# The tail of a four-layer kernel: normalization reordered, images in two places, logits in pairs

### What is the reference?

```python
t = t + _L2_attn_ref(_ln_t(t), ...)
t = t + _L2_ffn_ref(_ln_t(t), ...)     # tail, routed layer f = 0
t = t + _L3_attn_ref(_ln_t(t), ...)    # tail, attend
t = t + _L3_ffn_ref(_ln_t(t), ...)     # tail, routed layer f = 1

def _ln_t(v, eps=1e-5):                # over the 128 channels
    m = jnp.mean(v, axis=-1, keepdims=True)
    s = jnp.var(v, axis=-1, keepdims=True)
    return (v - m) / jnp.sqrt(s + eps)

def _L2_ffn_ref(x, gate_w, gate_b, weight1, weight2):   # 64 experts, K = 8
    logits = jnp.einsum('bsd,ed->bse', x, gate_w) + gate_b
    probs = jax.nn.softmax(logits, axis=1)
    vals, idx = jax.lax.top_k(probs.transpose(0, 2, 1), K)
    ...   # each expert pools its 8 tokens, a two-layer gelu network makes one vector of them,
    ...   # and that vector, weighted by the same probabilities, is added to the 8 tokens

def _L3_attn_ref(inputs, Wq, bq, Wk, bk, Wv, bv):
    q = inputs @ Wq + bq
    k = inputs @ Wk + bk
    v = inputs @ Wv + bv
    return q * jnp.sum(k * v, axis=1, keepdims=True)
```

### What was edited?

In the normalization VectorE now multiplies a chunk two chunks behind the subtraction, where it was one. The first four normalizations have no barrier between them; their images are loaded in chunks alternately into `xT` and the place of the logits (`Y`), each chunk with its own semaphore, and the wait for the tail's weights comes after them. Later images are loaded whole, alternately into `xT` and a free stretch of the arena, while the experts or the scatter before them run; stores are waited for only where their place is loaded again, or at the end of a layer. The logits of two images are computed as two products into the two halves of the partitions of PSUM, and ScalarE copies both with one instruction.

```diff
         x_kept = sem("image_kept_in_dram", False)
+        x_tail = [[sem(f"image_for_tail{u}_{c}", False) for c in range(NCH)] for u in range(2)]
+        x_whole = sem("image_for_scatter", False)
         x_back = [sem(f"image_back{c}", False) for c in range(NCH)]
...
 
-        def ln_pe(e, q, src):
+        def ln_pe(e, q, src, follows=False, landed=None):
             def mu(c):
-                if c >= 2:
+                if landed:
+                    landed(e, c)
+                if c >= 2 or follows:
                     e.wait_ge(l_c, of(q, c - 2, NCH))
                 e.matmul(ps[:, c % 2, :], mean128[:, :].to_broadcast([P, P]), src(c), start=True, stop=True).then_inc(l_mu, 1)
 
             def var(c):
                 e.wait_ge(l_sq, of(q, c, NCH))
-                if c >= 2:
+                if c >= 2 or follows:
                     e.wait_ge(l_rs, of(q, 2 * (c - 2), 2 * NCH))
...
 
-        def ln_act(e, q, dst):
+        def ln_act(e, q, dst, follows=False):
             for i in range(NCH + 1):
                 if i < NCH:
                     e.wait_ge(l_c, of(q, i, NCH))
-                    if i >= 2:
+                    if i >= 2 or follows:
                         e.wait_ge(l_var, of(q, i - 2, NCH))
                     e.activation(tmp[:, i % 2, :], dst(i), ACT.Square).then_inc(l_sq, 1)
                 if i >= 1:
                     c = i - 1
                     e.wait_ge(l_var, of(q, c, NCH))
-                    if c >= 2:
+                    if c >= 2 or follows:
                         e.wait_ge(l_n, of(q, c - 2, NCH))
                     e.activation(rstds[:, 2 + c % 2, :], ps[:, 2 + c % 2, :], ACT.Ln, bias=eps[:, 0:1]).then_inc(l_rs, 1)
                     e.wait_ge(l_rs, of(q, 2 * c, 2 * NCH))
                     e.activation(rstds[:, c % 2, :], rstds[:, 2 + c % 2, :], ACT.Exp, scale=-0.5).then_inc(l_rs, 1)
 
         def ln_dve(e, q, src, dst):
-            for i in range(NCH + 1):
+            for i in range(NCH + 2):
                 if i < NCH:
                     e.wait_ge(l_mu, of(q, i, NCH))
                     e.tensor_tensor(dst(i), src(i), ps[:, i % 2, :], ALU.subtract).then_inc(l_c, 1)
-                if i >= 1:
-                    c = i - 1
+                if i >= 2:
+                    c = i - 2
                     e.wait_ge(l_rs, of(q, 2 * c + 1, 2 * NCH))
...
         logit = Y
+        spare_x = arena[:, starts["a"]:starts["a"] + L]
+
+        def first_x(b):
+
+            return xT[:, :] if b % 2 == 0 else Y[:, 0, :]
+
+        def later_x(b):
+
+            return xT[:, :] if b % 2 == 0 else spare_x
+
+        def first_landed(b):
+
+            return lambda e, c: e.wait_ge(x_tail[b % 2][c], 16 * (b // 2 + 1))
+
         work = xT[:, :]
...
         class PeTail:
-            def norm(s, e, q, b):
-                ln_pe(e, q, cols(xT))
+            def norm(s, e, q, b, first=False):
+                if first:
+                    ln_pe(e, q, cols(first_x(b)), b > 0, first_landed(b))
+                else:
+                    ln_pe(e, q, cols(later_x(b)))
 
             def logits(s, e, f):
-                for b in range(B):
+                for p in range((B + 1) // 2):
                     for c in range(NCH):
-                        i = (f * B + b) * NCH + c
+                        i = (f * ((B + 1) // 2) + p) * NCH + c
                         e.wait_ge(lg_rdy, val(i) - 2)
-                        e.matmul(ps[E64 * (b % 2):E64 * (b % 2) + E64, c % 2, :], moe[f]["gw"], cols(img(b))(c),
-                                 start=True, stop=True).then_inc(lg_ps, 1)
+                        for b in range(2 * p, min(2 * p + 2, B)):
+                            a = E64 * (b % 2)
+                            m = e.matmul(ps[a:a + E64, c % 2, :], moe[f]["gw"], cols(img(b))(c), start=True, stop=True)
+                        m.then_inc(lg_ps, 1)
 
...
         class ActTail:
-            def norm(s, e, q, b):
-                ln_act(e, q, cols(img(b)))
+            def norm(s, e, q, b, first=False):
+                ln_act(e, q, cols(img(b)), first and b > 0)
 
             def logits(s, e, f):
-                for b in range(B):
+                for p in range((B + 1) // 2):
+                    n = rows(p)
                     for c in range(NCH):
-                        i = (f * B + b) * NCH + c
-                        a = E64 * (b % 2)
-                        e.wait_ge(lg_ps, val(i))
-                        e.activation(logit[a:a + E64, b // 2, c * T:c * T + T], ps[a:a + E64, c % 2, :], ACT.Identity,
-                                     bias=moe[f]["gb"][a:a + E64, :]).then_inc(lg_rdy, 1)
+                        e.wait_ge(lg_ps, val((f * ((B + 1) // 2) + p) * NCH + c))
+                        e.activation(logit[0:n, p, c * T:c * T + T], ps[0:n, c % 2, :], ACT.Identity,
+                                     bias=moe[f]["gb"][0:n, :]).then_inc(lg_rdy, 1)
 
...
         class DveTail:
-            def norm(s, e, q, b):
-                ln_dve(e, q, cols(xT), cols(img(b)))
+            def norm(s, e, q, b, first=False):
+                ln_dve(e, q, cols((first_x if first else later_x)(b)), cols(img(b)))
 
...
                 for c in range(NCH):
-                    x = cols(xT)(c)
+                    x = cols(later_x(b))(c)
                     e.wait_ge(f_ps2, val((f * B + b) * NCH + c))
...
                     e.wait_ge(q_out, val(b * NCH + c))
-                    x = cols(xT)(c)
+                    x = cols(later_x(b))(c)
                     e.tensor_tensor(x, x, tmp[:, c % 2, :], ALU.add).then_inc(q_add, 1)
 
...
...
             for b in range(B):
-                load("x", b)
-                end()
-                x.norm(e, B + b, b)
-                end()
+                load("first", b)
+                x.norm(e, B + b, b, True)
+            load("wait", 0)
+            end()
             for f in range(2):
...
                 end()
+                load("image", f * B)
                 x.outputs(e, f)
+                load("landed", f * B)
                 end()
                 for b in range(B):
-                    load("x", b)
-                    end()
+                    if b + 1 < B:
+                        load("image", f * B + b + 1)
                     x.scatter(e, f, b)
+                    if f == 1 and b + 1 < B:
+                        load("landed", f * B + b + 1)
                     end()
...
                         x.norm(e, 2 * B + 2 * b + 1, b)
+                        if b + 1 < B:
+                            load("landed", b + 1)
                         end()
                     else:
                         store(out, b)
-                        end()
+                load("stored", f)
+            end()
 
...
 
-            loads = [B * 16]
-
             def load(what, b):
...
                             e.dma_start(w[name], t[f"{name}_{m}"]).then_inc(s_w, 16)
+                elif what == "first":
+                    if b >= 2:
+                        e.wait_ge(l_n, of(B + b - 2, NCH - 1, NCH))
+                    for c in range(NCH):
+                        e.dma_start(first_x(b)[:, c * T:c * T + T], res[b, :, c * T:c * T + T]).then_inc(x_tail[b % 2][c], 16)
+                elif what == "wait":
                     e.wait_ge(s_w, 16 * (N_WEIGHTS + 12))
+                elif what == "image":
+                    if b % B >= 2 or b >= B:
+                        e.wait_ge(s_store, B * 16 + 16 * (b - 1 if b % B else b))
+                    e.dma_start(later_x(b % B), res[b % B]).then_inc(x_whole, 16)
+                elif what == "landed":
+                    e.wait_ge(x_whole, 16 * b + 16)
                 else:
-                    e.dma_start(xT[:], res[b]).then_inc(s_x, 16)
-                    loads[0] += 16
-                    e.wait_ge(s_x, loads[0])
-
-            stored = [B * 16]
+                    e.wait_ge(s_store, B * 16 + 16 * (b + 1) * B)
 
             def store(dst, b):
-                e.dma_start(dst[b], xT[:]).then_inc(s_store, 16)
-                stored[0] += 16
-                e.wait_ge(s_store, stored[0])
+                e.dma_start(dst[b], later_x(b)).then_inc(s_store, 16)
 
```

### Where does the old version spend its time?

How to read it: one execution, slowest core, us unless ns; L and a number is a source line. 1 busy time by engine, 2 the same in 40 slices (tenths; PEclk the granted TensorE clock), 3 DMA queues, 4 the chain that set the end, 5 groups by cost and what they waited for, 6 DMA issues and landing times. The chain is left out here.

```text
span 18633.9 us, 706423 instructions
## 1 busy us (share of the span) xinstructions
PE 15035.1 (81%) x316868; PEld 8046.1 (43%) x316868; DVE 12315.6 (66%) x13376; ACT 13878.3 (74%) x23431; POOL 11188.6 (60%) x5861
## 2 busy tenths in 40 slices
PE   8888988777888888777888898777788898877566
PEld 4554554223554554323554455322455455422233
DVE  8997997105997999202998899510799799810232
ACT  5776886996775887897776688799577588799632
POOL 7995997003995999000998799400599599800000
PEclk9999999888999999888999999988999999988887
DMA  1221221001221222000221222100122122200023
GB/s 54 60 62 51 72 73 51 1 1 34 61 62 46 73 73 72 6 1 10 61 62 54 60 72 74 33 1 1 48 62 62 48 73 73 59 1 1 24 99 117
DMA packets 486136, 908.54 MB, mean 49 GB/s; under 512 B 86896, under 2 KB 93696, under 8 KB 478992
## 3 DMA queue, kind: packets, MB, share of 16 engines
q1 hardware_dynamic: 483088, 863.20, 15.5%
HBM read 656.29 MB, written 38.80 MB: 37 GB/s over the span
## 5 line engine op out<-in xcount | busy, mean ns | idle before, releaser
L709 POOL TENSOR_TENSOR arena<-xT,arena 128x1024 f32<-128x1024 f32 x4096 | 9721.1, 2472 | 99.7 <-DVE xT L607 90.1
L607 DVE TENSOR_TENSOR_SCAN xT<-arena,ps 128x512 f32<-128x512 f32 x7168 | 8617.5, 1263 | 271.7 <-ACT arena L527 83.2
L527 ACT ACTIVATE arena<-arena,na 128x512 f32<-128x512 f32 x8192 | 5781.3, 718 | 2413.1 <-DVE xT L607 2313.2
L381 PEld LDWEIGHTS ps<-arena 64*64 64x64 f32 x262144 | 4379.2, 138 | 3956.1 <-DVE xT L607 2431.4
L381 PE MATMUL ps<-arena 64*64 64x64 f32 x262144 | 4949.8, 225 | 1065.7 <-DVE xT L607 999.1
L403 PE MATMUL ps<-arena,pair 128*64 128x512 f32 x16384 | 4348.9, 629 | 236.5 <-POOL arena L709 231.7
L1205 ACT ACTIVATE arena<-V,arena 128x1536 f32<-128x1536 f32 (+42 forms) x3072 | 4099.9, 1428 | 80.4 <-PE ps L1167 79.6
L1167 PE MATMUL ps<-arena,w2pick 128*32 128x512 f32 (+3 forms) x18432 | 2361.9, 655 | 1215.8 <-ACT arena L1195 747.2
L1230 DVE COPY arena<-ps 128x512 f32<-128x512 f32 (+2 forms) x576 | 356.5, 644 | 3602.2 <-PE ps L1143 3602.2
L1255 POOL TENSOR_SCALAR_AFFINE_SELECT arena<-arena 128x128 f32<-128x128 f32 x128 | 37.4, 292 | 4482.9 <-ACT arena L1195 4482.9
L1167 PEld LDWEIGHTS ps<-arena,w2pick 128*32 128x32 f32 x18432 | 586.2, 123 | 2796.1 <-issue 1214.2
(11 more groups left out here) (210 smaller groups left out, 10189.6 us busy)
## 6 DMA issues: line engine op xcount, KB each, us to landing
arena<-c_rows_dram SPq DMA_DIRECT2D x4096, 128.0 KB, 2.9
arena<-arena SPq DMA_DIRECT2D x640, 256.0 KB
arena<-in_u_dram SPq DMA_DIRECT2D x64, 1024.0 KB, 7.4
residual_dram<-xT SPq DMA_DIRECT2D x12, 2048.0 KB, 6.3
xT<-residual_dram SPq DMA_DIRECT2D x12, 2048.0 KB, 7.9
xT<-in_xT_dram SPq DMA_DIRECT2D x4, 2048.0 KB, 8.0
xT<-in_xT_dram SPq DMA_DIRECT2D x32, 256.0 KB, 5.1
xT<-residual_dram SPq DMA_DIRECT2D x32, 256.0 KB, 4.5
```

The source lines that it names most:

```text
L381: m = e.matmul(b[HP * x:HP * x + HP, u, at:at + HP], duT[HP * r:HP * r + HP, it % 2, j, g * HP:g * HP + HP], D[HP * r:HP * r + HP, 2 * q + ...
L527: e.activation(decay[:, j % NA, :], turned(d) if st.turn_b else d, ACT.Exp, scale=w["na"][:, st.kw, g, q:q + 1]).then_inc(a_ready, 1)
L607: e.tensor_tensor_scan(H[:, 2 * (i % NHS) + h, :], decay[:, j % NA, :], b_pair(i)[:, h, :], first, ALU.mult, ALU.add).then_inc(scan_done, 1)
L709: e.tensor_tensor(G[:, 2 * (i % NGS):2 * (i % NGS) + 2, :], H[:, 2 * (i % NHS):2 * (i % NHS) + 2, :], c.to_broadcast([P, 2, T]), ALU.mult) ...
```

### How fast was the old version?

| | |
|---|---|
| median of three runs (lowest to highest) | 18626.63 us (18598.25 to 18627.37) |
| profiled execution: time, span | 18635.63 us, 18633.9 us |
| busy share of the span: PE, DVE, ACT, POOL | 81%, 66%, 74%, 60% |
| store of the last residual, before the tail's first instruction | starts at 17463.95 us of the span |
| the tail's share of PE in the last two of 40 slices | 6 tenths each |
| DVE, ACT in the last two slices | 3 and 2 tenths, 3 and 2 tenths |
| POOL in the last two slices | 0 |

### What was predicted before the run?

The prediction took one chunk's whole chain as the normalization's limit, then ScalarE, with barriers and exposed loads in the tail. Gains of 67 + 62 + 30 + 28 + 52 = 239 us gave 18,388 us, range 18,350 to 18,435.

### Did it help?

New time over old: 0.9845, so faster.

The changed kernel takes 18331.62 us (median of 4 runs, 18316.22 to 18351.16) against 18626.14 us (median of 4, 18598.25 to 18627.37): a ratio of 0.9845, with a 95% interval of 0.983 to 0.9861, or 294.5 us less. The forecast was 18,388 us with a range down to 18,350, so the kernel became faster as forecast and by more than the range allowed.

What follows compares the result with a forecast made beforehand.

Steps and rivals of the forecast that it cites:

- The change acts only in the tail: Only the last 1,160 us or so gain; the 17,464 us ahead of them stay unchanged.
- 239 us: Forecast gain in the tail: 67 + 62 + 30 + 28 + 52 us.
- What sets the pace of the normalization: Tail normalizations: one chunk's whole chain, near 3.2 us, is the period; with the change ScalarE's, about 1.9 us.
- The feared loss: Rival: TensorE at low clock limits normalizations to 3.5 us a chunk; with halves not overlapping, about 18,510 us; no separate chance.
- The size of that step: Normalizations in the tail: about 1.9 us a chunk, some 19.5 us an image, 8 us less; eight later ones 62 us.
- the phase of the first four normalizations: Start of the tail: without loads and barriers between them about 80 us, 67 us less.
- All later loads hidden: Routed layers: four exposed loads of 7.87 us in the first saved, 30 us; the last stretch keeps no load.
- its 70 us for the end of the second layer: Last stretch of 122.6 us: four scatters of 14.00 us, one store of 6.24 us and barriers remain, 52 us less.
- Halves of TensorE overlap: Logits, both layers: two products on halves overlap, 16 pairs need about 17 us, 14 less each, 28 in all.
- 62 + 30: Images of the first routed layer: 62 us from eight later normalizations, 30 us from four exposed loads.

### Why was the prediction right in its direction and too small?

The main cause of the measured 294.5 us is the order of the product in the normalization: alone on the kernel before it takes the time from 18623.2 to 18484.1 us, 139 us. The images' places, early loads and missing barriers alone are worth 103.6 us, and putting the logits of the kernel after back to one image at a time costs 31.8 us.

**"The change acts only in the tail": wrong, and this is the step that put the time below the range of 18,350 to 18,435 us.** The helper that was reordered is also called by the attention in the main loop, the kernel's long first part, once for each of four images. There the eight products of an image span 12.2 us where they spanned 20.7 us, 8.5 us less. With only these four normalizations put back to the old order the kernel took 18362.2 us, inside the range, against 18331.6 us: the term that the prediction put at nothing is worth 30.6 us. Its 239 us with 4 x 8.5 = 34 us more would have been 18,354 us, inside the range too.

In the two profiled executions the main loop shortened by more, 61.7 us: 43.8 us in its four attentions and 17.9 us elsewhere. Over six profiled executions, one of each of six kernels, the four attentions together took 4990.7 to 5003.9 us with the old order and 4960.1 to 4967.6 us with the new one, 33 us between the means. The rest of the loop took 12,445 to 12,460 us with the old order and 12,442 to 12,467 us with the new one, so there the order shows no gain. The two longest of these six, 12,460 and 12,467 us, are the two kernels with the old loads and barriers; that something else in the changed program shortened the rest of the loop a little is not ruled out.

**What sets the pace of the normalization: right, with one correction.** The prediction had one chunk's whole chain as the period. The trace of before has a loop of 3.22 us a chunk through VectorE and ScalarE, and TensorE was not the limit; but the loop joins the square of one chunk to the logarithm of the chunk before it, and the products on TensorE are not in it. With VectorE's product two chunks behind the subtraction, the loop reaches over two chunks and ScalarE is the pace. The feared loss, TensorE at its low clock through the normalizations, did not come: its granted clock is 1.00 in the steady ones and 0.89 in one that follows a scatter. (The time given for that rival, about 18,510 us, counts a normalization as unchanged; at its 3.5 us a chunk against 3.22 us before, twelve of them would add 27 us and make it about 18,540 us.)

**The size of that step: too small.** I had taken 1.9 us a chunk from ScalarE's busy time, and 8 us less an image (for eight images 62 us, where 8 x 8 is 64). The period is 1.76 us, though the three instructions last 0.61 + 0.67 + 0.63 = 1.91 us, because the logarithm starts 0.52 us after the square and the next square 0.54 us after the exponential: 0.09 us of overlap each time. Page "ScalarE: Activation LUTs" of the Trainium skill, section "What ACT_TABLE_LOAD costs", says that back-to-back activations overlap by about 93 ns; the trace agrees for these two pairs, and shows no such overlap between the logarithm and the exponential that waits for it. So the second normalization of an image in the first routed layer went from 27.5 to 18.2 us on the chain of waits, 9.3 us, and not 8, and the phase of the first four normalizations lost 75.4 us where 67 were forecast.

**All later loads hidden: wrong for two of eight.** The prediction counted four hidden loads in the first routed layer, and its 70 us for the end of the second layer (four scatters, one store, barriers) hold no load. The first image of each layer is loaded behind the barrier that ends the experts, not while they run, with only a short output stage beside it: 7.81 and 7.65 us stay on the chain of waits. Thus the scatters and stores of the second layer lost 45.3 us and not the forecast 52; about 3 us of that difference are that the forecast started from a stretch of 122.6 us of the kernel before, which begins 3 us ahead of its first load. For the other six loads the step holds: with the transfers and barriers changed alone the images of the first routed layer lost 21.2 us, and in the kernel after the last four scatters follow each other every 14.9 us.

**Halves of TensorE overlap: right.** The logits of one layer, thirty-two products one after the other, took 31.10 us; as sixteen pairs they take 16.69 and 16.57 us, 1.04 us a pair against 0.97 us for one product before. The forecast of 28 us for both layers compares with 30.2 us. Page "TensorEngine Tiling (Array Packing)" of the Trainium skill, section "Theoretical Speedup", allows up to 2x where a small dimension is at most 64; the trace has 31.10/16.69 = 1.86.

In the tail alone the sum was 239 us forecast against 257.7 us in the profiled executions: 8 us more in the phase of the first four normalizations, 9 more in the images of the first routed layer (101.4 against 62 + 30), 2 more in the logits, 7 less at the end, and 5 in stages that no step counted. Together these misses are 19 us, some against the others; with them alone the forecast of 18,388 us would have become 18,369 us, inside the range.

### What carries over to other kernels?

Before costing a changed helper, list every call of it: here a quarter of its calls stood outside the stretch that the change seemed to be about. Where each engine's order is fixed, write down the loop of instructions that closes on itself; moving one member a step further behind spreads that loop over one more chunk, and the next limit is read from starts, not from busy time, since neighbouring instructions overlap. And a load is hidden only if it is issued ahead of the work that it should hide behind.

### What did the runs show of the hardware that I had not expected?

TensorE stayed at 1.2 GHz through four scatters in a row; a scatter is eight products that add the experts' outputs to one image. A window of the kernel after, with length, busy us of PE, PEld, DVE, ACT and POOL with their instructions, PEclk, DMA share and GB/s:

```profile
18248.00:18307.00 59.00, 55.96 (x64) 19.50 (x64) 21.46 (x32) 0.00 (x0) 0.00 (x0) 0.50 0.54 214
```

It is busy for 55.96 of 59.00 us with products over 64 partitions, and the granted clock is 0.50 throughout, where the logits, over 128 partitions and busy for 16.67 of 17.20 us, were granted 0.90. Page "TensorE: Matmul & The Clock Gate" of the Trainium skill, section "What's actually happening", has a busy engine released to 2.4 GHz; in this stretch the measurement differs, and it decides. I had expected the scatters to run at the low clock because the single ones did, but not that they stay there once nothing longer than 0.92 us stands between them. One scatter of the first routed layer began at the full clock and lost it while TensorE was busy: TensorE had been idle for 2.31 us when the scatter started at 17869.90 us, the granted clock was 0.93 in its first us and 0.50 from 17870.90 us on, and it took 13.16 us, where the other scatters of the kernel took 14.00 us. What keeps the clock down was not tried.

The same code also took different times where the clock rose and fell at other moments. The stage after the first scan of the second image, in the windows of the kernel before and of the kernel after:

```profile
5809.20:5892.40 83.20, 64.23 (x128) 25.35 (x128) 39.14 (x56) 41.66 (x58) 0.00 (x0) 0.90 0.08 26
```
```profile
5797.20:5876.00 78.80, 59.99 (x128) 24.00 (x128) 39.14 (x56) 41.66 (x58) 0.00 (x0) 0.96 0.08 27
```

The change does not touch this stage, and the instructions of all engines are the same in number; TensorE's 128 take 64.23 us at a mean granted clock of 0.90 and 59.99 us at 0.96, and the stage is 4.4 us shorter. In the kernel before the clock is 0.50 over the first 8 us and falls to 0.70 towards the end of the stage; in the kernel after it is 0.57 over the first 8 us and 1.00 from there on. The four such stages, one for each image, take 329.7 us before and 317.1 us after, so 12.6 us of the 17.9 us that the main loop lost outside its attentions lie in them. In the four other profiled executions they take 318.1 to 329.5 us. Whether the changed program or chance moved the clock stays open. A difference of this size there is not to be credited to an edit without a run that undoes it.
